# Fourth attention: the keys' normalising multiplication on VectorE, behind the next block's sum

### What does this kernel compute?

```
def rms_norm(x, w, eps=1e-06):
    var = jnp.mean(xf * xf, axis=-1, keepdims=True)
    return w * (xf * jax.lax.rsqrt(var + eps)).astype(x.dtype)
...
q = (hidden_states @ Wq).reshape(B, S, N_HEADS, HEAD_DIM)              # 16 heads of 128
k = (encoder_hidden_states @ Wk).reshape(B, S_enc, N_KV_HEADS, HEAD_DIM)  # 4 heads of 128, 16 x 128 context rows
v = (encoder_hidden_states @ Wv).reshape(B, S_enc, N_KV_HEADS, HEAD_DIM)
q = rms_norm(q, q_norm_w)
k = rms_norm(k, k_norm_w)
...
scores = jnp.einsum('bqhd,bkhd->bhqk', q, k) * scale
probs = jax.nn.softmax(scores, axis=-1)
out = jnp.einsum('bhqk,bkhd->bqhd', probs, v).reshape(B, S, N_HEADS * HEAD_DIM) @ Wo
```

### What does the change do?

VectorE does the multiplication: that of block b-1 behind the sum of block b, that of block 15 behind its own sum. Block 10's thereby stands behind the layer norm and the sum of block 11. POOL keeps the roots.

```diff
             vs.eng.wait_ge(k3_sq, b + 1)
             nc.vector.tensor_reduce(k_ss[:, b, :], k_sq[:, b % 2, :, :], axis=AX.X, op=ALU.add).then_inc(k3_ss, 1)
+            if b:
+                keys3_normed(vs, b - 1)
 
         def keys3_gpsimd(gs, b):
             eng = gs.eng
             eng.wait_ge(k3_ss, b + 1)
             after(eng, k3_rs, b)
             rsqrt_gpsimd(gs, k_rs[:, b, :], k_ss[:, b, :], 1.0 / P, EPS_RMS, at=2 * G3).then_inc(k3_rs, 1)
+
+        def keys3_normed(vs, b):
+            eng = vs.eng
             eng.wait_ge(k3_rs, b + 1)
             eng.wait_ge(k3_read, b + 1)
-            nc.gpsimd.tensor_tensor(k_nat[:, b % 2, :, :], k_nat[:, b % 2, :, :], k_rs[:, b, :].unsqueeze(2).broadcast_to([P, G3, P]), ALU.mult
+            nc.vector.tensor_tensor(k_nat[:, b % 2, :, :], k_nat[:, b % 2, :, :], k_rs[:, b, :].unsqueeze(2).broadcast_to([P, G3, P]), ALU.mult
                                     ).then_inc(k3_n, 1)
...
                 ln_vector(vs, 6)
                 for b in range(KEYS3_BETWEEN, CTILES):
                     keys3_vector(vs, b)
+                keys3_normed(vs, CTILES - 1)
```

### What does the profiler show before the change?

How to read it: one execution, slowest core, us unless ns; L and a number is a source line. 1 busy time by engine, 2 the same in 40 slices (tenths; PEclk the granted TensorE clock), 3 DMA queues, 4 the chain that set the end, 5 groups by cost and what they waited for, 6 DMA issues and landing times.

```text
span 558.8 us, 8749 instructions; the slowest of 8 cores (552.8 to 558.8 us)
## 1 busy us (share of the span) xinstructions
PE 445.9 (80%) x3205; PEld 301.1 (54%) x3205; DVE 359.5 (64%) x743; ACT 270.6 (48%) x557; POOL 234.8 (42%) x288
## 2 busy tenths in 40 slices
PE   1997999978679895688788848677689699957996
PEld 0553788855434433144444434333359589846895
DVE  3345686767779994689888944687422354046776
ACT  2674364445310432789888964355452445123441
POOL 3555266323230000377777850855653200033782
PEclk9999899999778898588988677798999859976999
DMA  7972000039320007599999992500440004000000
GB/s 223 308 230 88 1 1 1 1 100 323 108 75 1 0 0 226 119 175 160 163 179 179 164 161 99 203 0 1 177 143 1 0 2 162 9 0 1 1 1 19
DMA packets 74705, 53.17 MB, mean 95 GB/s; under 512 B 69829, under 2 KB 70901, under 8 KB 72616
## 3 DMA queue, kind: packets, MB, share of 16 engines
q1 hardware_dynamic: 74664, 52.63, 39.1%
HBM read 35.58 MB, written 0.26 MB: 64 GB/s over the span
## 4 chain that ended last, share of the span: by engine, by line
PE 52%; DVE 20%; POOL 9%; issue 8%; ACT 5%; DMA 4%; SPq 1%; POOLq 0%; DVEq 0%; ACTq 0%
PE ps L380 11%; POOL arena_b L1440 4%; PE ps L1873 4%; DVE arena_a L1482 4%; PE ps L2140 3%; PE ps L1116 3%; PE ps L2147 3%; PE ps L2109 3%; DMA arena_c<-arena_b 2%; PE ps L1249 2%; PE ps L668 2%; PE ps L329 2%; PE ps L1318 2%; POOL arena_c L150 2%; PE ps L1578 1%
## 5 line engine op out<-in xcount | busy, mean ns | idle before, releaser
L1482 DVE TENSOR_SCALAR_CACHE_REDUCE arena_a<-ps,arena_c 128x1024 bf16<-128x1024 f32 x64 | 84.0, 1313 | 11.6 <-PE ps L1578 5.3
L1538 ACT ACTIVATE arena_a<-ps,arena_c 128x1024 f32<-128x1024 f32 x64 | 76.5, 1196 | 4.8 <-DVE arena_a L1482 4.8
L1578 PE MATMUL ps<-arena_c 128*128 128x512 bf16 x128 | 46.8, 460 | 15.8 <-ACT arena_a L1538 14.4
L148 POOL TENSOR_SCALAR var_e<-bn_mv 128x2 f32<-128x2 f32 x8 | 1.5, 191 | 134.2 <-DVE bn_mv L160 134.2
L1873 PE MATMUL ps<-arena_b,ctxT 128*128 128x512 f32 x104 | 52.3, 639 | 2.7 <-DVE x_res L1500 1.5
L380 PE MATMUL ps<-arena_c_r 128*128 128x256 f32 x306 | 46.8, 312 | 0.9 <-DVE arena_c_r L560 0.9
L380 PEld LDWEIGHTS ps<-arena_c_r 128*128 128x128 f32 x306 | 42.8, 215 | 3.3 <-DVE arena_c_r L560 1.1
L1440 POOL TENSOR_SCALAR arena_b<-arena_a,arena_c 128x1024 f16<-128x1024 f32 x32 | 35.8, 1119 | 3.4 <-DMA arena_c<-arena_b 0.3
L1440 POOL TENSOR_SCALAR arena_b<-arena_a 128x1024 f16<-128x1024 f32 x32 | 33.4, 1045 | 2.5
L1873 PEld LDWEIGHTS ps<-arena_b,ctxT 128*128 128x128 f32 x104 | 20.2, 207 | 21.9 <-issue 19.3
L1578 PEld LDWEIGHTS ps<-arena_c 128*128 128x128 bf16 x128 | 9.2, 104 | 41.3 <-ACT arena_a L1538 34.0
(11 more groups left out here) (321 smaller groups left out, 1066.4 us busy)
## 6 DMA issues: line engine op xcount, KB each, us to landing
arena_a<-in_m_wa SPq DMA_DIRECT2D x1, 2176.0 KB, 8.5
arena_a<-in_m_wb SPq DMA_DIRECT2D x1, 2176.0 KB, 14.5
arena_b<-in_m_w SPq DMA_DIRECT2D x1, 2176.0 KB, 10.1
ctxT<-in_ctxT SPq DMA_DIRECT2D x1, 2048.0 KB, 11.9
arena_a<-in_m_wa SPq DMA_DIRECT2D x1, 2048.0 KB, 14.7
arena_a<-in_m_wb SPq DMA_DIRECT2D x1, 2048.0 KB, 20.6
arena_a<-in_m_w SPq DMA_DIRECT2D x1, 2048.0 KB, 29.8
arena_a<-in_ctx SPq DMA_DIRECT2D x1, 2048.0 KB, 9.7
```

The source lines that it names most:

```text
L1482: nc.vector.tensor_scalar(scaled, score(i, half), nsq[:, j, h:h + 1], start, ALU.mult, ALU.min, accum_out=bias[:, i % 2, half:half + 1]).t ...
L1538: nc.scalar.activation(part(n, half, ex), score(n, half), ACT.Exp, scale=sq[:, j, h:h + 1], bias=bias[:, n % 2, half:half + 1], accum_out= ...
L1578: m = nc.tensor.matmul(score(n, half)[:, b * BANK:(b + 1) * BANK], a2_qT[:, h, j * P:(j + 1) * P], a2_kT[:, h // 2, (2 * half + b) * BANK: ...
```

### How long did it take before?

| what | value |
|---|---|
| median of 3 runs | 564.73 us (563.07 to 564.89) |
| profiled execution | 560.62 us, span 558.8 us on its slowest core (core 3) |
| spans of the eight cores | 552.8 to 558.8 us |
| TensorE, VectorE, ScalarE, POOL busy | 445.9, 359.5, 270.6, 234.8 us |
| 349 to 418 us: the keys and the third feed-forward | |
| TensorE waiting for POOL's multiplication, ahead of a turn | 17.8 us, 10 times |

### What happened to the run time?

Run time went up by 4.6%.

The changed kernel takes 590.67 us (median of 4, from 589.64), the one before 564.81 us (median of 4): a ratio of 1.046, 95% interval 1.041 to 1.051.

What follows compares the result with a forecast made beforehand. A serial loop through the sixteen key blocks was to bound the kernel: 78 us up to the queries instead of 61, 17 more, all on the path, perhaps 1 coming back; 580.5 us predicted, range 573 to 585.

Steps and rivals of the forecast that it cites:

- The serial loop, 4.5 us a round: Key blocks: sum 0.69, multiplication 0.69, turn to projection 0.49, projection 1.88, square 0.60, with hand-overs about 4.5 us.
- 78 us against 61: Stretch from second sum to queries: nine intervals 40.5, five VectorE rounds 28, other work about 8, last turn's wait 1.4.
- The multiplication's price on VectorE, 0.69 us: In each key block's chain: VectorE's multiplication takes about 0.69 us, in place of POOL's 1.04.
- VectorE's own share in five rounds, 5.6 us each: Five key rounds where VectorE's feed-forward work also stands in the loop: 5.6 us each, 28 together.
- perhaps 1 comes back from a better clock and POOL's shorter operations: Against the 17 us added ahead of the queries: perhaps 1 us returned by a better clock and POOL's shorter operations.
- a term of 8 us for several things: Keys' stretch: TensorE's other work in the loop, low clock early on, layer norm before block 10's multiplication; about 8 us.
- The way to the other side: Key blocks: VectorE has slack, POOL's shorter chain saves 1.04 us in most, ending at 558 us; faster by over 0.3%: 0.04.

### Why was the prediction right in its direction and wrong in its size?

The main cause of the loss: VectorE multiplied a block only behind the next block's sum, while TensorE turned it ahead of the projection after that, so projection, square, sum, multiplication and turn ran one after another for every block, and TensorE's clock fell with the pauses (0.77 from the first turn to the last, where it had been 0.92). That stretch grew from 66.8 to 91.8 us, and the kernel by 25.9. The same place in the order with the multiplication left on POOL cost 1.071; with the turns moved one block further back, and nothing else undone, the kernel took 0.996 of the time before.

- **The serial loop, 4.5 us a round.** Right at the full clock. In a second execution of the same changed kernel, on a core with a clock of 0.90 over the stretch, three rounds at a clock of 1.00 with nothing but a projection and a turn on TensorE took 4.38, 4.45 and 4.54 us (a fourth, with the layer norm in it, 6.37). The rounds were forecast to add up, from the second sum to the queries, to 78 us against 61. With TensorE's pauses filled by matmuls of no use, and so the clock at full, they took 76.9, though the filling made a bare round longer, 4.73 us instead of 4.38. So the sum holds, but only for a kernel whose clock holds.
- **The multiplication's price on VectorE, 0.69 us.** Right: 0.681 at the median.
- **VectorE's own share in five rounds, 5.6 us each.** About right: with the pauses filled, the five rounds from the fourth sum to the ninth, in which VectorE hardly waited for its sum (0 to 1.2 us), took 6.9, 6.2, 4.7, 5.4 and 5.8, 29.0 in sum against 28. As a load it was a small part of the loss: 15 more operations of that length on VectorE, with the old order, added 2.9 us to the stretch of 67.
- **The clock: "perhaps 1 comes back from a better clock and POOL's shorter operations".** This step failed, and in its sign. The sum had priced every round's projection at the 1.88 us of the kernel before, and held a low clock only "early on", inside a term of 8 us for several things. But the change made TensorE wait 2.0 us or more in every round, 33.1 us in 15 waits instead of 17.8 in 10, and from the second sum to the queries, on the slowest core, the granted clock was 0.76 instead of 0.92. There the last fourteen projections took 41.0 us instead of 29.2, and those stand in the loop, one behind the other: 11.8 us on the path. Filling the pauses brought the clock to 1.00 and the kernel from 1.046 to 1.028 times the time before (intervals 1.041 to 1.051 and 1.022 to 1.035). Of the 25.0 us by which the stretch from first to last turn grew, 12 at most are then the loop at the full clock (78.9 us instead of 66.8), and 13 or more came with the low clock; in the whole kernel filling gave back about 10. Seen from the clock of the kernel before: two cores of the changed kernel that were granted 0.90 took 83.9 us, 17 more than before, as much as the sum had forecast. The 8 us from there to 91.8 are what it lacked.
- **The way to the other side** (slack on VectorE, POOL's 1.04 us saved, 558 us) did not come about in this order. With the loop opened the kernel took 558.75 to 562.76 us, which cannot be told from the time before.

The Trainium skill says in TensorE: Matmul & The Clock Gate, in Part 1: The HAM clock gate, that "the default state is throttled, and activity releases the throttle". The rows agree: 0.76 with pauses in every round, 1.00 with the pauses filled. By that rule a change that adds waits to TensorE's path can also slow the work between them, and that was to be read beside the sum.

How far the clock falls stays open: with the same pauses, the cores of the changed kernel were granted 0.69 to 0.86 in one execution and 0.76 to 0.90 in another, and with the pauses filled two cores of one execution had 0.81.

### What carries over to other kernels?

Before an operation is hung behind the next step's work, follow the in-order engine that consumes it: if that engine issues the step after next only behind the consumer, a pipeline two deep becomes a loop one deep, whatever the operation costs; moving the consumer back by one step opens it. Price the matmuls of such a loop at the low clock as well as the high one, since the waits that the loop makes can lower it: here a bare round took 4.38 us at a clock of 1.00 and 5.91 at 0.71. And an experiment that fills the pauses with matmuls of no use tells the two costs apart.

### What did the runs show of the hardware?

- Extra matmuls made a kernel faster. With three of them in each of TensorE's pauses, the last 14 projections of the keys ran at 1.9 us each in the mean (26.5 by 14) instead of 2.9 (41.0 by 14), and in one execution all eight cores were granted a clock of 1.00 over the stretch. In another execution of it, two cores with TensorE as busy were granted 0.81, the same in each 10 us of the stretch.
- The loss differed by core within one execution. The changed kernel's stretch from first to last turn took 98.2 us on the core with a clock of 0.69 and 85.2 on the one with 0.86, though all do the same work.
- With the multiplication left on POOL but moved behind the next block's sum, POOL's operation on 128x512 took 1.04 us at the median and 1.95 us in five of its sixteen cases. In those five it began 0.16 or 0.17 us behind a VectorE operation of 1.22 us on 128x1024 or 128x2048 fp32 and ran beside it; that the two hinder each other was not tried.
